# Feed-forward of a fused four-stage block: GpSimd's normalisation moved from the gated layer to the second one, and the second weights' flag taken inside the layer ahead

**Trace summary.** The page is one execution under the profiler, slowest core; times in us unless marked ns, Lnnn a source line. Parts: engine busy times, 40 slices in busy tenths (PEclk is TensorE's granted clock), DMA queues, the critical chain, the costliest instruction groups (busy, mean ns, idle before and its releaser), DMA issues.

```text
span 809.1 us, 11322 instructions
## 1 busy us (share of the span) xinstructions
PE 749.0 (93%) x4178; PEld 580.0 (72%) x4178; DVE 459.4 (57%) x894; ACT 247.8 (31%) x455; POOL 182.1 (23%) x183
## 2 busy tenths in 40 slices
PE   5999899999899999999999999998888699999995
PEld 3766576678677878887888778775555598677674
DVE  3546479888972593249433943278798752333331
ACT  1615133142321132122222221236566332223221
POOL 2012235552100020002000200046565211222221
PEclk9979999999999999999999999998999899999998
DMA  9970800003100000000000000009112779799850
GB/s 325 380 243 2 362 2 1 0 1 130 80 2 2 2 2 2 2 2 2 2 3 2 2 2 2 2 15 368 48 49 83 254 273 317 260 283 300 306 165 7
DMA packets 21726, 86.64 MB, mean 107 GB/s; under 512 B 3229, under 2 KB 12384, under 8 KB 16352
## 3 DMA queue, kind: packets, MB, share of 16 engines
q1 hardware_dynamic: 19088, 78.18, 27.3%
q0 software_dynamic: 2560, 7.34, 2.8%
HBM read 79.22 MB, written 18.35 MB: 121 GB/s over the span
## 4 chain that ended last, share of the span: by engine, by line
PE 71%; DVE 18%; issue 6%; ACT 2%; DMA 2%; POOL 1%; SPq 0%; DVEq 0%; POOLq 0%; ACTq 0%
PE ps L1172 30%; PE ps L2170 8%; PE ps L2143 6%; PE ps L591 5%; PE ps L542 4%; PE ps L2135 3%; DVE f_ha_hi L1272 2%; DVE f_raw L1266 2%; PE ps L1324 2%; PE ps L528 2%; DVE head_max L1780 1%; PE ps L620 1%; DVE head_sum L1789 1%; PE ps L1536 1%; DMA xs<-rows,token_in 1%
## 5 line engine op out<-in xcount | busy, mean ns | idle before, releaser
L1249 ACT ACTIVATE f_raw<-ps,cols 128x512 f32<-128x512 f32 x96 | 66.2, 690 | 250.4 <-PE ps L1172 220.4
L1172 PE MATMUL ps<-f_hb_hi,fh 128*128 128x512 f32 x256 | 101.2, 395 | 2.5 <-DVE inexact L376 2.5
L1172 PE MATMUL ps<-f_ha_hi,fh 128*128 128x512 f32 x256 | 100.0, 391 | 3.2 <-ACT f_raw L1249 3.2
L1172 PE MATMUL ps<-f_hb_lo,fh 128*128 128x512 f32 x256 | 100.4, 392 | 0.0
L1172 PE MATMUL ps<-f_ha_lo,fh 128*128 128x512 f32 x256 | 99.6, 389 | 0.0
L1272 DVE CAST f_ha_hi<-f_raw 128x512 fp32r<-128x512 f32 x64 | 32.8, 512 | 89.3 <-ACT f_raw L1249 88.2
L2170 PE MATMUL ps<-ew,hT 128*128 (+1 forms) x320 | 72.8, 381 | 2.8 <-ACT hT L2223 1.8
L2170 PEld LDWEIGHTS ps<-ew,hT 128*128 128x128 f32 (+1 forms) x320 | 52.5, 169 | 17.2 <-issue 5.0
L1076 POOL TENSOR_TENSOR rstd_all<-var_eps,const 128x4 f32<-128x4 f32 x4 | 4.1, 1036 | 244.8 <-DVE var_eps L337 244.8
L1172 PEld LDWEIGHTS ps<-f_ha_hi,fh 128*128 128x128 f32 x256 | 48.1, 188 | 14.8 <-DVE f_ha_lo L1273 4.9
L1172 PEld LDWEIGHTS ps<-f_hb_hi,fh 128*128 128x128 f32 x256 | 48.7, 190 | 12.9 <-DVE f_hb_lo L1273 2.6
(11 more groups left out here) (320 smaller groups left out, 1355.9 us busy)
## 6 DMA issues: line engine op xcount, KB each, us to landing
ew<-in_ew SPq DMA_DIRECT2D x27, 1028.0 KB, 7.5
fh<-fh_copy SPq DMA_DIRECT2D x2, 4096.0 KB, 14.3
ew<-in_ew SPq DMA_DIRECT2D x1, 8192.0 KB, 22.5
b_rows<-in_eb SPq DMA_DIRECT2D x14, 256.0 KB, 4.3
fw<-fw_copy SPq DMA_DIRECT2D x3, 1024.0 KB, 7.1
x_res<-in_x SPq DMA_DIRECT2D x4, 512.0 KB, 11.0
rows<-x_res SPq DMA_DIRECT2D x4, 512.0 KB, 3.6
rows<-xn_e SPq DMA_DIRECT2D x4, 512.0 KB, 3.1
```

Of the source, the lines that this page charges most:

```text
L1172: ins = nc.tensor.matmul(out, *((xk, wk) if swap else (wk, xk)), start=(k == 0 and part == 0), stop=(k == w.shape[1] - 1 and part == 1))
L1249: nc.scalar.activation(f_raw[:, m % 3, :], ps[:, ring_bank(n), :], ACT.Silu if m < KH else ACT.Gelu, scale=col(("w1_s", "h1_s", "h2_s")[m ...
```

**Old kernel.**

| | us |
|---|---|
| median of three runs | 806.73 |
| profiled execution, its time | 811.0 |
| profiled execution, its span | 809.1 |
| TensorE busy | 749.0 (93%) |
| VectorE busy | 459.4 (57%) |
| ScalarE busy | 247.8 (31%) |
| GpSimd busy | 182.1 (23%) |

**Task.**

```python
h = silu(_tlin(x, w1_w, w1_s)) * _tlin(x, w2_w, w2_s)      # gated layer, 256 -> 1024
h = gelu(_tlin(h, h1_w, h1_s), approximate=False)          # second layer, 1024 -> 1024
h = gelu(_tlin(h, h2_w, h2_s), approximate=False)          # third layer, 1024 -> 1024
return _tlin(h, w3_w, w3_s)                                # 1024 -> 256
...
x = x + _L0_ffn_ref(_layernorm(x, axis=-1), ...)
```

**Patch.** Three edits. GpSimd's `normalise` waits for the ninth split of the turn (first one of the second layer) instead of for the columns. In turn 0, `take_bits` is placed on VectorE after block m = 13 instead of 15. On TensorE the narrow matmul moves from the start of the third layer to after the sixth product of the second layer, and the wait and the register load to after the seventh.

```diff
         def ffn_gpsimd(pool):
             for i in range(B):
 
-                after(pool, f_tp_full, i, KD, KD)
+                after(pool, f_split, i, F_HID, KH + 1)
                 normalise(pool, x_in[:], (i + 1) % B, f_in, i + 1, 2, 0)
...
                 for at_, w, src in ((2 * KH, fh1, f_ha), (3 * KH, fh2, f_hb)):
-                    if w is fh2 and i == 0:
-                        all_partitions_bits(pe, 1, 0)
-                        pe.wait_ge(f_checked, 2)
-                        second = pe.value_load(inexact[0:1, 1:2])
                     flag = first if w is fh1 else second
...
                     for o in range(2, KH):
                         ring_free(pe, i, at_ + o)
                         product(flag, ps[:, ring_bank(at_ + o), :], w, src, parts[o], slice(0, S), f_mm_full)
+                        if w is fh1 and i == 0 and o == KH - 3:
+                            all_partitions_bits(pe, 1, 0)
+                        if w is fh1 and i == 0 and o == KH - 2:
+                            pe.wait_ge(f_checked, 2)
+                            second = pe.value_load(inexact[0:1, 1:2])
...
-                    if m == 2 * KH - 1 and i == 0:
+                    if m == 2 * KH - 3 and i == 0:
                         take_bits(dve, 1, 0)
```

**Estimate beforehand.** The prediction took TensorE as the bound, stalled in the feed-forward stage by VectorE standing still behind GpSimd and by the flag wait. Gains 8.8 + 2.0 = 10.8 us; 806.73 - 10.8 = 796.0, range 793 to 801.

**Effect.** The edit saved 1.5% of the run time.

The changed kernel takes 797.1 us (median of six runs, 796.07 to 801.22); six runs of the kernel before give 810.37. The ratio is 0.9848, 95% interval 0.9815 to 0.988: faster by 1.5%, some 12.3 us, clear of no change and less than 2%. The two medians lie 13.3 apart. The forecast was 796.0 in a range of 793 to 801, faster by 10.8.

A forecast was written before the change was run, and what follows sets the result against it.

The forecast's parts named there:

- What bounds it: Feed-forward stage: TensorE carries 71% of the chain; its nine short stalls, 6.7 us, come from VectorE delayed by GpSimd.
- The standstill: VectorE's cast and subtraction stand still until GpSimd's normalising instruction ends; gated products came 2.67 to 2.99 us late.
- Term 1: Moving normalisation out of the gated layer removes nine TensorE stalls: 9.1 less 0.3 left, 8.8 us gained.
- The second layer's cover: Second layer, turns 1 to 3: 2.5 us slack per block and six banks hide about 3 us standstill, costing nothing.
- pace rival: Gated layer: VectorE's 1.85 us a block against 1.82 stays the bound; gain only 6.5, time 800.2; chance 0.10.
- slower rival: Second layer: VectorE's delay reaches TensorE through ScalarE, 3.3 us a turn, 13.2 in all; time 811; chance 0.05.
- Term 2: Asking for the flag inside turn 0's second layer cuts the loss from 4.19 to 2.2: 2.0 us gained.
- The new wait: Before turn 0's eighth second-layer product, TensorE still waits some 1.75 us for the flag's cast, delayed by GpSimd.
- the old loss: Kernel before, around the flag: 4.19 us lost by TensorE, 2.55 the wait and 1.64 the half-speed stretch behind it.
- strict reading of the lock: Second layer: both GpSimd instructions are dead time for VectorE, 3.8 us instead of 2.9; time 796.9.
- Flag in time: Turn 0's second layer: the flag is there by 234.3, gain 8.8 + 3.8 = 12.6, time 794.1; chance 0.20.
- Half-speed again: TensorE's clock falls behind the new flag wait as behind the old: gain 9.2, time 797.5; chance 0.15.

The follow-up runs named there:

- e1: Kernel before with only the normalisation's later wait (first second-layer split), flag left at the layer border: 799.93 us, ratio 0.9854.
- e5: Changed kernel with normalisation split: first instruction back in the gated layer, second in the second layer (turn 0: after its sixth split): 799.31 us, one execution.
- e6: Kernel before with one more GpSimd instruction of the same shape ahead of the two in each turn's gated layer: 813.64 us, one execution.
- e3: Changed kernel, but turn 0's normalisation waits for the sixth second-layer split instead of the first: 799.67 us, ratio 0.9866.
- e4: Changed kernel with the flag's wait and load one product later, at the border of the layers: 795.52 us, ratio 0.9802.
- e2: Changed kernel with the normalisation's wait put back in the gated layer, so only the flag's move remains: 803.56 us, ratio 0.9914.
- e7: The kernel of e4 run again, in more rounds, beside the changed kernel: 799.64 us, ratio 0.9862.
- e8: The changed kernel run once more, unaltered, beside e7: 799.88 us, ratio 0.9845.

**Why the prediction was right, and where its sizes were off.**

**What bounds it.** Right. The chain moved from 71 to 81% TensorE, and e1, e5 and e6 show that beyond the slack TensorE loses what VectorE is delayed by, one for one. The standstill is also where the statement above that the engines meet only through semaphores falls short: the 2.26 and 2.12 us are the lengths of VectorE instructions that had started, and no wait for a semaphore is part of them.

**Term 1** (8.8 us from the gated layer). Right; e1 gives 9.0. That a stall costs 0.27 more than its idle time was needed for it: idle time alone would have given 6.7. The rest of 0.3 us at the entry of turn 0's second layer is there: starts at 209.49, 210.00 and 210.33 in the changed kernel, 0.39 us more than two plain steps. The second layer's cover held in turns 1 to 3. The pace rival and the slower rival both fail: no wait on a gated product or on ScalarE is left.

**Term 2** (2.0 us from the flag). Right in mechanism, small in size: between e1 and the changed kernel lie 2.5. The new wait was costed well. With 0.8 us added for the later start of the stage in this run, the forecast's GpSimd start was 228.3 (228.36 measured), the flag's cast at 236.9 (ended 236.87), TensorE's restart at 237.5 (237.41). The mis-sized number is the old loss, taken as 4.19. In e1's turn 0 the second layer takes 31.9 us against 29.0 in the other turns, 2.9 more; 0.1 of that is the slow second step at its entry, 2.8 the narrow matmul and the wait. The third layer takes 31.55 against 29.81, 1.7 more for the half-speed stretch. That is 4.5 in all. I had counted the narrow matmul as an ordinary step of 0.23, although the changed kernel's side of the sum was charged for it. The new loss, taken as 2.2, is 2.05 by the same reckoning (31.16 against 29.01, less 0.1).

The two instructions lost (2.26 - 0.69) + (2.12 - 0.42) = 3.27 us, and the flag's cast came 2.8 later than in e3, counted from the start of turn 0 (41.73 against 38.90), where 2.9 was forecast. Dead time for the whole of both GpSimd instructions would have been 3.8, and the measurement decides against it. That figure was the strict reading of the lock in the Trainium skill, "SBUF — State Buffer", "SBUF: two separate sides".

**The rivals.** *Flag in time* fails in the changed kernel, with 1.50 us of waiting; e3 and e4 reach it. *Half-speed again* fails as well, as the next rows show.

**The clock.** No half-speed stretch after the new wait, as forecast: the granted clock stays at 1.00 (2.4 GHz).

```profile
237.00:240.00 3.00, 2.60 (x11) 2.17 (x12) 0.90 (x2) 0.00 (x0) 0.00 (x0) 1.00 0.00 0
```

The ground for that choice was weak, and that it held is in part luck. The row of 569 to 572 in the earlier trace rows holds the idle gap itself and not what came behind it. Behind it the clock did stay at 1.00 in the kernel before; but in the changed kernel's own trace the same matmul, after the same idle gap (1.83 us against 1.84), runs into a stretch at 0.50:

```profile
572.00:575.00 3.00, 2.99 (x26) 1.43 (x28) 0.54 (x2) 1.20 (x2) 3.00 (x2) 1.00 0.02 5
```

```profile
560.12 2.79 PE L1566 MATMUL ps<-c_pT,v_blocks 128*32 128x512 f32 x12 [1.83 <-ACT c_pT L1706]
```

```profile
560.00:563.00 3.00, 2.88 (x16) 0.68 (x16) 0.66 (x2) 0.60 (x1) 3.00 (x2) 0.50 0.02 5
```

**Base.** The forecast time went out from 806.73, the median of three runs that spread over 5 us; six runs gave 810.37. By the medians the gain was 13.3, 2.5 us larger than forecast, and the base was 3.6 us too low; the two errors partly cancel in 796.0 against 797.1, so that the nearness of the time is luck in part. In the stage alone, where no base is needed, 11.5 stand against 10.8. Carrying the profiled execution's own time, 811.0 - 10.8 = 800.2, would have missed by 3.1 in the other direction.

**Open.** 12.3 us by the ratio, or 13.3 by the medians, stand against 11.5 in the stage; the other 0.8 or 1.8 lies within the spread of the parts outside it, and no run here assigns it.

**What to carry to other kernels.**

When an engine off the critical path slows another one by standing in its way, look where the slowed engine has slack, and put the work there; the loss is its delay less the slack, so measure both in the layer and the turn at hand. Before joining two edits, ask whether they meet on the same engine: each alone was worth 9.0 and 4.5 us, together 2.0 less, because one put its work into the backlog on which the other waits. Where runs spread more than an edit is worth, compare distances inside the stage, taken from the traces.

**What was not expected of the hardware.**

The spread between runs lies largely ahead of the stage, in a stretch that no edit touches: over the ten traces the start of turn 0 differs by 4.9 us, the part behind the stage by 2.9 (272.2 to 275.1). The start goes with TensorE's clock. Between 30 and 60 us TensorE is busy for 28.20 us both in the trace of before, at a mean granted clock of 0.83 and with 133 matmuls, and in that of e2, at 0.94 and with 160; turn 0 starts at 194.2 and 191.6. It is latest, at 195.4, in e1 (0.83, and 0.94 once more in 90 to 120), and earliest, at 190.5, in e7 (1.00).

```profile
30.00:60.00 30.00, 28.20 (x133) 19.91 (x131) 16.98 (x32) 8.37 (x15) 2.46 (x4) 0.83 0.84 283
```

```profile
30.00:60.00 30.00, 28.20 (x160) 19.65 (x159) 19.89 (x36) 11.13 (x19) 3.98 (x5) 0.94 0.85 283
```

In the feed-forward stage the clock fell behind the idle stretches of 2.5 us in all three traces that have one (before, e1, e6), and not behind those of 1.5 us (changed, e8, and a merged stall of 1.48 in e2 and of 1.49 in e6). The length of the idle stretch alone does not decide it, though. Behind the one of 1.8 us in the third stage the clock fell in some traces (changed, e5, e6) and not in others (before, e4). And in the changed trace it was 0.50 from 92.5 to 95.5 us, though no idle stretch in the forty us before was longer than 1.1. What else decides it no run here shows.
